# Variances of the second and third norm from ScalarE squares, four buffers of normalised rows, first-norm statistics and weight splits spread over the steps

### What is the reference?

```
x = x + layernorm(attn(layernorm(x)))     # attn: r, k, v by 128x128 weights of x mixed with the token before,
                                          # out_t = A + exp(u + k) * (v * B + cnt),  A = e^-w A + e^k v,  B = e^w B + e^-k
                                          # attn = (sigmoid(r) * out) @ Wo.T
x = x + layernorm(ffn(layernorm(x)))      # softmax over 8 experts (gate_W), the best 2 of them, each silu(x w1) * (x w3) @ w2,
                                          # F = 512, weighted; plus a shared ffn of the same size; each half
```

### What does the change do?

The second norm's variance came from bn_stats and bn_aggr on VectorE. Now ScalarE squares the attention output in PSUM, with the sum over a row accumulated, and adds epsilon; woT has its mean removed, so the mean is zero. The third norm's comes from ScalarE's squares of the residual with the first norm's mean as its bias, since the attention branch adds none to it. The residual on VectorE moves ahead of Aprev, and the routing operations between the mixing ones are placed anew. xf, idx and their semaphores have four buffers for two, taking the space of the expert stage's xs, and the loops are unrolled by four. The first norm's statistics and its power on GpSimd are made for one batch a step instead of in five groups. The weight splits (ScalarE rounds, VectorE subtracts) go from four a step in steps 2 to 6 to three a step in steps 4 to 9, with their loads and the image's write moved behind them (step 10 for 7).

```diff
@@ -196,15 +197,15 @@
-        xf = sb("xf", [P, 2, J, XW])
+        xf = sb("xf", [P, 4, J, XW])
-        st1 = sb("st1", [P, 4 * J, 6])
-        mv1 = sb("mv1", [P, NB * J, 2])
-        veps1, nmean1 = sb("veps1", [P, NB * J]), sb("nmean1", [P, NB * J])
+        st1 = sb("st1", [P, J, 6])
+        mv1 = sb("mv1", [P, J, 2])
+        veps1, nmean1 = sb("veps1", [P, J]), sb("nmean1", [P, NB * J])
-        st3 = sb("st3", [P, J, 6])
-        mv3 = sb("mv3", [P, 2, J, 2])
-        veps3, nmean3 = sb("veps3", [P, 2, J]), sb("nmean3", [P, 2, J])
+        nmean1s = sb("nmean1s", [P, NB * J])
+        var2, var3 = sb("var2", [P, J]), sb("var3", [P, J])
+        veps3, epsc = sb("veps3", [P, J]), sb("epsc", [P, 1])
...
@@ -335,19 +337,12 @@
                 return sh_h[:, n - 2 * E, :], sh_l[:, n - 2 * E, :], raw_w
             return w13h[:, n % E, n // E, :], w13l[:, n % E, n // E, :], raw_w
-        def first_groups(t):
-
-            return {0: [1], 1: [2], 2: [3], 4: [4]}.get(t, []) if isinstance(t, int) else []
-
         def splits(t):
-            if not isinstance(t, int):
-                return ()
-            half = E // 2
-            return range((t - 2) * half, min((t - 1) * half, SPLITS)) if 2 <= t <= 6 else ()
-
-        def group_of(b):
-            return sum(b >= end for _, end in GROUPS)
+            return range((t - 4) * 3, (t - 3) * 3) if isinstance(t, int) and 4 <= t < 4 + SPLITS // 3 else ()
+
+        def tiles_of(small, b):
+            return small[:, b * J:(b + 1) * J] if isinstance(b, int) else small[:, bass.ds(b * J, J)]
...
@@ -401,8 +396,8 @@
             def mix(t, par, half):
                 if isinstance(t, int) and t == MIX_END:
                     load_early(0)
-                if isinstance(t, int) and t in (3, 4, 5):
-                    load_w13(t - 1)
+                if isinstance(t, int) and t in (6, 7, 8):
+                    load_w13(t - 4)
                 c = t - 5
                 if within(c, NB):
...
@@ -513,15 +508,14 @@
                 g.tensor_tensor(nb, nm, rs, ALU.mult).then_inc(done, 1)
                 me.end()
-            def rsqrt1(g):
-                tiles = slice(GROUPS[g][0] * J, GROUPS[g][1] * J)
-                rsqrt(Own(pool, own["pool1"], 1, g, pool_passed), ln1_stats, g + 1,
-                      veps1[:, tiles], nmean1[:, tiles], rstd1[:, tiles], nbias1[:, tiles], ln1_rstd,
-                      tiles.stop - tiles.start)
+            def rsqrt1(b):
+                rsqrt(Own(pool, own["pool1"], 1, b, pool_passed), ln1_stats, b + 1,
+                      veps1[:, :], tiles_of(nmean1, b), tiles_of(rstd1, b), tiles_of(nbias1, b), ln1_rstd, J)
             rsqrt1(0)
-            def step(t, par, half):
+            def step(t, q4, _):
+                par = q4 % 2
                 m, b, r, c, d = t - 2, t - 3, t - 4, t - 5, t - 6
                 def scatter(k, q):
...
@@ -530,11 +524,19 @@
                             xs_d[:, :], bass.IndirectOffsetOnAxis(ap=idx[:, q, k * J + j:k * J + j + 1], axis=0),
                             xf[:, q, j, :], None).then_inc(scattered[q], 16)
+                if within(t, NB) and not early(t, 1):
+                    rsqrt1(t)
                 if within(d, NB):
-                    scatter(1, par)
+                    scatter(1, (q4 - 2) % 4)
                 if within(r, NB):
-                    rsqrt(Own(pool, own["pool3"], 1, r, pool_passed), ln3_stats, r + 1,
-                          veps3[:, par, :], nmean3[:, par, :], rstd3[:, par, :], nbias3[:, par, :], ln3_rstd, J)
+                    tiles = slice(r * J, (r + 1) * J) if isinstance(r, int) else bass.ds(r * J, J)
+                    me = Own(pool, own["pool3"], 1, r, pool_passed)
+                    pool.wait_ge(ln3_stats, r + 1)
+                    pool.sem_inc(pool_passed, 1)
+                    me.did(g.tensor_tensor(rstd3[:, par, :], veps3[:, :], mhalf[:, 0:J], ALU.pow))
+                    me.settle()
+                    g.tensor_tensor(nbias3[:, par, :], nmean1[:, tiles], rstd3[:, par, :], ALU.mult).then_inc(ln3_rstd, 1)
+                    me.end()
                 if within(b, NB):
                     pool.wait_ge(ln2_stats, b + 1)
                     pool.sem_inc(pool_passed, 1)
...
@@ -542,17 +544,15 @@
-                    scatter(0, 1 - par)
+                    scatter(0, (q4 - 1) % 4)
-                for group in first_groups(t):
-                    rsqrt1(group)
-
-            pipeline(pool, NB, 6, step)
+
+            pipeline(pool, NB, 6, step, turn=4)
...
@@ -649,35 +647,56 @@
                      .then_inc(expl_ready, 1)
                 if within(a, NB):
-                    act.wait_ge(ln1_rstd, group_of(a) + 1 if isinstance(a, int) else len(GROUPS))
+                    act.wait_ge(ln1_rstd, a + 1)
                     wait(act, xT_psum, a)
                     act.sem_inc(act_passed, 1)
                     norm(lambda j: xn[:, j, :], xcols(a), tiles_of(rstd1, a), tiles_of(nbias1, a)).then_inc(xn_ready, 1)
                     wait(act, v_psum, a - 1)
                     act.wait_ge(xT_psum, a + 1)
                     s.activation(xT[:, q, 2:T + 2], ps_xT[:, :], ACT.Copy).then_inc(xT_ready, 1)
+                if within(r, NB):
+
+                    act.wait_ge(residual_done, r + 1)
+                    act.sem_inc(act_passed, 1)
+                    for j in range(J):
+                        last = s.activation(an[:, j, :], xcols(r)[:, j, :], ACT.Square, bias=tiles_of(nmean1s, r)[:, j:j + 1],
+                                            scale=D ** -0.5, accum_out=var3[:, j:j + 1])
+                    last.then_inc(squares3, 1)
+                    act.wait_ge(squares3, r + 1)
+                    s.activation(veps3[:, :], var3[:, :], ACT.Identity, bias=epsc[:, 0:1]).then_inc(ln3_stats, 1)
                 for n in splits(t):
                     if n % (E // 2) == 0:
                         act.wait_ge(w13_in[n // (E // 2)], 32 if n == 2 * E else 16)
                         act.sem_inc(act_passed, 1)
                     hi, _, raw_w = weight(n)
                     s.activation(hi, raw_w, ACT.Copy).then_inc(hi_ready, 1)
+                if within(b, NB):
+
+                    act.wait_ge(attn_psum, b + 1)
+                    wait(act, residual_done, b)
+                    act.sem_inc(act_passed, 1)
+                    for j in range(J):
+                        last = s.activation(an[:, j, :], ps_attn[:, j * D:(j + 1) * D], ACT.Square, scale=D ** -0.5,
+                                            accum_out=var2[:, j:j + 1])
+                    last.then_inc(squares2, 1)
+                    act.wait_ge(squares2, b + 1)
+                    s.activation(veps2[:, :], var2[:, :], ACT.Identity, bias=epsc[:, 0:1]).then_inc(ln2_stats, 1)
                 if within(r, NB):
-                    wait_turns(act, scattered, SEL * J * 16, r, par)
+                    wait_turns(act, scattered, SEL * J * 16, r, q4)
                     act.wait_ge(ln3_rstd, r + 1)
                     act.sem_inc(act_passed, 1)
-                    norm(lambda j: xf[:, par, j, 0:D], xcols(r), rstd3[:, par, :], nbias3[:, par, :])\
+                    norm(lambda j: xf[:, q4, j, 0:D], xcols(r), rstd3[:, par, :], nbias3[:, par, :])\
                         .then_inc(xf_ready, 1)
                 if within(b, NB):
-                    wait(act, residual_done, b)
                     act.wait_ge(ln2_rstd, b + 1)
+                    act.sem_inc(act_passed, 1)
                     for j in range(J):
                         last = s.activation(an[:, j, :], ps_attn[:, j * D:(j + 1) * D], ACT.Copy, scale=rstd2[:, j:j + 1])
                     last.then_inc(an_ready, 1)
-            pipeline(act, NB, 5, step)
+            pipeline(act, NB, 5, step, turn=4, head=12)
             act.wait_ge(y_ready, NB)
...
@@ -911,25 +931,26 @@
         def _(dve):
             v = nc.vector
-            stats1 = Own(dve, own["stats1"], NB * J + len(GROUPS), 0)
-
-            def first_stats(g):
-
-                start, stop = GROUPS[g]
-                dve.wait_ge(x_in[g], 16 * (stop - start))
+            def first_stats(b):
+
+                stats1 = Own(dve, own["stats1"], J + 1, b)
+                if isinstance(b, int) and b in X_AT:
+                    start, stop = GROUPS[X_AT[b]]
+                    dve.wait_ge(x_in[X_AT[b]], 16 * (stop - start))
+                    dve.sem_inc(dve_passed, 1)
+                for j in range(J):
+                    stats1.did(v.bn_stats(st1[:, j, :], xcols(b)[:, j, :]))
+                stats1.settle()
+                wait(dve, ln1_rstd, b)
                 dve.sem_inc(dve_passed, 1)
-                for b in range(start, stop):
-                    for j in range(J):
-                        stats1.did(v.bn_stats(st1[:, (b - start) * J + j, :], xcols(b)[:, j, :]))
-                stats1.settle()
-                dve.sem_inc(dve_passed, 1)
-                for n in range((stop - start) * J):
```

(100 more changed lines are left out.)

### What does the profiler show before the change?

One profiled execution on the slowest core, in us unless ns is written; L12 is line 12 of the kernel. 1 busy time (PEld: TensorE's weight loads), 2 busy tenths in 40 slices (PEclk: granted clock), 3 DMA queues, 4 the chain that ended last, 5 costly groups with the idle time before them and its releaser, 6 DMA issues.

```text
span 838.6 us, 16415 instructions
## 1 busy us (share of the span) xinstructions
PE 686.6 (82%) x4587; PEld 584.5 (70%) x4587; DVE 495.4 (59%) x1738; ACT 339.4 (40%) x739; POOL 435.5 (52%) x460
## 2 busy tenths in 40 slices
PE   4555757778663459999999989999899999999992
PEld 2233324334342339999889889999899987888882
DVE  6898977978978453433334334433333338778774
ACT  3454535544452313434333334334334424454452
POOL 4224775887888754666565546666556621111111
PEclk9898887977996579999999999999999999999997
DMA  9223791111111256212888673112722122343331
GB/s 281 82 67 108 267 330 52 56 44 66 45 61 54 95 172 233 54 54 65 285 291 287 228 248 112 54 54 57 267 73 57 48 78 88 111 132 100 113 104 46
DMA packets 82231, 105.16 MB, mean 125 GB/s; under 512 B 16247, under 2 KB 66187, under 8 KB 78746
## 3 DMA queue, kind: packets, MB, share of 16 engines
q1 hardware_dynamic: 63040, 51.42, 20.2%
q0 software_dynamic: 19136, 53.41, 18.6%
q10 hardware_dynamic: 26, 0.01, 0.0%
HBM read 126.64 MB, written 38.83 MB: 197 GB/s over the span
## 4 chain that ended last, share of the span: by engine, by line
PE 56%; DVE 13%; POOL 10%; DMA 9%; issue 9%; ACT 2%; SPq 0%; DVEq 0%; POOLq 0%; ACTq 0%
PE bank L864 13%; PE bank L762 10%; PE bank L764 10%; PE bank L763 10%; POOL xs_rows L529 7%; PE bank L779 6%; DMA w13h<-expert_weights,wcol 5%; DMA xs_rows<-xf,idx 2%; PE bank L787 2%; PE bank L881 2%; PE bank L813 2%; PE bank L788 1%; DVE w13l L1191 1%; DMA w13l<-expert_weights,wcol 1%; POOL rstd L511 1%
## 5 line engine op out<-in xcount | busy, mean ns | idle before, releaser
L580 POOL DMA_INDIRECT ys_rows<-raw,yrow x142 | 141.0, 993 | 136.2 <-ACT raw L708 109.6
L529 POOL DMA_INDIRECT xs_rows<-xf,idx x128 | 140.9, 1101 | 47.5 <-issue 35.1
L511 POOL TENSOR_TENSOR rstd<-veps,mhalf 128x4 f32<-128x4 f32 (+2 forms) x37 | 45.4, 1226 | 156.4 <-DVE nmean L1340 122.3
L695 ACT ACTIVATE xT<-bank 128x512 f32<-128x512 f32 x142 | 85.1, 600 | 94.0 <-PE bank L764 90.6
L1245 DVE TENSOR_TENSOR th<-bank,xT 128x512 f32<-128x512 f32 x72 | 49.8, 692 | 92.2 <-PE bank L764 92.1
L1245 DVE TENSOR_TENSOR ekcnt<-bank,xT 128x512 f32<-128x512 f32 x70 | 48.4, 692 | 90.4 <-PE bank L764 90.3
L762 PE MATMUL bank<-xsTh,w13h 128*128 128x256 f32 x288 | 85.9, 298 | 9.8 <-DMA w13h<-expert_weights,wcol 8.7
L762 PE MATMUL bank<-xsTh,w13l 128*128 128x256 f32 x280 | 82.7, 295 | 2.3 <-DMA w13l<-expert_weights,wcol 2.3
L764 PE MATMUL bank<-xsTh,w13h 128*128 128x256 f32 x288 | 82.0, 285 | 0.0
L763 PE MATMUL bank<-xsTl,w13h 128*128 128x256 f32 x288 | 82.0, 285 | 0.0
L764 PE MATMUL bank<-xsTh,w13l 128*128 128x256 f32 x280 | 79.6, 284 | 0.0
(11 more groups left out here) (170 smaller groups left out, 1631.7 us busy)
## 6 DMA issues: line engine op xcount, KB each, us to landing
xs<-xs_rows SPq DMA_DIRECT2D x71, 130.0 KB, 2.2
stage<-ys_rows SPq DMA_DIRECT2D x16, 512.0 KB, 4.2
x_all<-in_L_attn_x_dram SPq DMA_DIRECT2D x16, 256.0 KB, 5.2
stage<-in_L_ffn_w_e_dram SPq DMA_DIRECT2D x4, 1024.0 KB, 6.2
xfT_batches<-xfT SPq DMA_DIRECT2D x16, 256.0 KB, 2.1
expert_weights<-w13h SPq DMA_DIRECT2D x1, 4096.0 KB, 14.5
expert_weights<-w13l SPq DMA_DIRECT2D x1, 4096.0 KB, 30.0
xfT<-xfT_batches SPq DMA_DIRECT2D x16, 256.0 KB, 2.7
```

The lines of the kernel that those rows point to most:

```text
L511: me.did(g.tensor_tensor(rs, ve, mhalf[:, 0:width], ALU.pow))
L529: pool.indirect_dma_start(xs_d[:, :], bass.IndirectOffsetOnAxis(ap=idx[:, q, k * J + j:k * J + j + 1], axis=0), xf[:, q, j, :], None).then ...
L580: pool.indirect_dma_start(ys_d[:, :], bass.IndirectOffsetOnAxis(ap=yrow[:, at, j:j + 1], axis=0), ys[:, at % 2, j * D:(j + 1) * D], None, ...
L695: s.activation(sg[n], ps_g[n][:, :], ACT.Silu).then_inc(silu_ready, 1)
```

### How fast was the old version?

| | |
|---|---|
| time, median of 3 runs | 835.09 us (833.62 to 836.92) |
| profiled execution | 840.38 us, its span 838.6 us |
| busy over the span | PE 82%, DVE 59%, ACT 40%, POOL 52% |
| mixing stage, busy in 200 to 250 us | PE 35.4, DVE 42.3, ACT 24.5, POOL 40.4 us |
| one on VectorE in 150 to 270 us | scan Aprev 1.21, ekcnt 0.67, residual 0.69, vb 0.68 to 0.73, y 0.68 us |
| the statistics there, four of them | bn_stats 1.16 (attention) and 1.05 us (residual), bn_aggr 0.4 us each; the three small operations behind them 0.2 us each |
| one power of rstd2 on GpSimd there | 1.31 us |
| chain of waits in the first 50 us | attn 2.0, v projection 2.8 us; later transposes 0.9, attn 1.0 us |
| chain there, on VectorE | 16 bn_stats and 16 bn_aggr of a group 3.1 + 1.2, four splits 2.4 us |
| scatter's issue gap on the chain | 0.30 us |
| ScalarE's wait for scatters before xf | 13.8 us in 20 to 130 us, 7.4 in 130 to 290 |

### What did the forecast say?

The prediction took a 17.4 us loop through all engines, above GpSimd's 16.1, to bound the mixing steps; the sixteenth y moved from 263 to 293 us, +30, cut to +25 for overlap: 860 us, between 840 and 873.

### Faster or slower?

Run time went up by 3.0%.

The changed kernel takes 862.02 us (median of 4 runs, 854.61 to 866.27) against 834.76 (4 runs, 833.62 to 836.92): a ratio of 1.0295, interval 1.0251 to 1.0339, so 27 us slower. The profiled execution took 858.88 us, its span 857.0. A run more than 1.5% above the fastest of its kernel counts as slow, and ratios are of fast runs alone.

The account below looks back on a forecast made before the run.

Parts of the forecast that it names:

- the sum: Mixing stage: the loop's waits added to 17.4 us a step, giving +30 us for the kernel, taken as +25.
- a loop through all engines: Mixing stage: residual to y 5.1, TensorE 4.7, xT 0.7, squares 2.0 and 1.85, xf 1.65, an 1.1, hand-overs 0.3 us.
- Its own need: GpSimd in mixing: a power and a product more (1.0 + 0.6 us) raise a step from 14.4 to about 16.1 us.
- The six steps with splits: Mixing steps with weight splits: about 1.5 us more each than 17.4, counted as 6 x 18.5 us.
- the lighter first step: Start of mixing: a little less time, taking the sixteenth y from 297 to 293 us.
- the first y: Start of mixing: the first y comes 4 us sooner, at 29 us.
- the sixteenth: Last y of mixing: near 29 + 9 x 17.4 + 6 x 18.5 = 297, less a little: 293 against 263 us.
- The drain behind it: After the sixteenth y: the scatters keep their 40 us.
- The second norm's squares: ScalarE, before it writes xf and an: four squares of the second norm add 1.85 us to the loop.
- The lighter start: First mixing steps: 2.4 us of splits and 4.3 us of grouped statistics lighter; first y 4 us sooner.
- ScalarE's waits for scatters: ScalarE in mixing: four buffers remove some 20 us of these waits, which lay mostly in GpSimd's shadow.
- The way to the other side: Mixing: squares overlap everything, scatters run at 0.96 us, first scatter 14 us forward, giving 824 us; chance 0.10 faster.

### Why was the prediction right?

It forecast 860 us; measured were 862.02. The main cause it gave is the measured one, but the closeness of the number is in part luck, since errors of the sum offset each other. Point by point:

- **The cause was named: a loop through all engines, closed by ScalarE's squares.** A loop is a chain of waits from one step's y to the next step's y, and its length sets the step. It is the main cause of the measured outcome. In the changed kernel the third norm's squares stand behind xT in ScalarE's order and ahead of xf. The chain of one step, 17.48 us, runs y, attn, v projection, transposes, xT, squares (1.64 us), epsilon (0.30), GpSimd's power (1.05), xf, its transposes, k projection, logits, y. Moving these squares, unchanged, to the place ahead of xT where ScalarE idled 4.1 us a step brought 862.0 to 836.2 us, and putting the third norm's statistics back on VectorE brought 838.4. With both norms' squares undone, and the four buffers and the spread work kept, the kernel took 834.0, as before the change. These three edits also brought TensorE's clock back up: between 95 and 157 us the mean granted clock was 0.64 in the changed kernel and 0.81 to 0.89 in the kernel before and in these three. The clock's own share in the steps with splits was not separated; in the later steps the clock was alike (0.83 against 0.85) and a step still took 17.0 us for 14.9.
- **GpSimd was rightly dropped as the limit.** It had been full before; with the change it waits 1.9 us a step for ScalarE. With the first norm's work grouped again, so that GpSimd did less, the kernel took 865.5 us and the wait grew to 3.6. Its own need, forecast at 16.1 us a step, was 15.6: scatters with issue 11.3, three powers of 1.38, 1.04 and 1.01, two products of 0.38 and 0.20, and 0.3 between dependent ones.
- **The sizes.** A step was forecast at 17.4 us and took 17.0 in the mean. The six steps with splits were forecast at 18.5 and took 19.5 (y at 39.77 to 156.99), with the lower clock above in the last three of them, which was not forecast. That is 6 us more than the sum had; the other nine took 147 us for 157, or for 153 with the lighter first step that the forecast allowed for, and the first y came at 26.8 us for 29. So the sixteenth came at 290.9 for 293. The drain behind it took 39 us for 40. The sum also holds a slip: it gives the split steps 1.5 us more than 17.4, but counts them at 18.5. Its +30 us was cut to +25 for overlap, and measured were +27.
- **One branch was named wrongly.** The sum went from an through the residual, Aprev and ekcnt to y. Putting the residual back behind the two alone gave 865.0 us. A parallel branch of nearly the same length, xf's transposes, the k projection, the logits and the two routing operations ahead of y, held the step: VectorE's idle time ahead of the routing's maximum, waiting for the logits, grew from 4.0 to 15.8 us in seven steps. Only with y also ahead of the routing did the kernel take 837.9 us. The forecast said that y waits for these two routing operations, but its sum holds them only inside the 5.1 us of VectorE's work from residual to y, not as a wait for TensorE.
- **The second norm's squares** were in the sum with 1.85 us, for which it gives no row. Its records come to 1.84 us a step, but on the chain of the split steps they take 1.03, and in the other steps they run beside GpSimd's power for the third norm and are not on it. That path, which the sum left out (0.14 + 1.05 + 0.20 us and hand-overs, 1.8 in all from epsilon to xf), takes as long, so the sum held by luck here. With the third norm's statistics alone back the kernel took 838.4, with both 834.0; in the 4.4 us between them the order on VectorE differs too, and the second norm's squares alone were not undone.
- **The gains.** The lighter start was worth 6 us at the first y, for 4 forecast. ScalarE's waits for scatters, 21.2 us before, are gone, and were indeed in GpSimd's shadow as far as the runs tell: with four buffers and all the spreading but no squares the time was that of before. The four buffers alone were not run.
- **The way to the other side,** 824 us, did not come. Scatters took 1.11 us in the mean as before (1.12), not 0.96, and the first scatter came 3 us sooner, at 71.98 for 75.06, not 14.

The Trainium skill, "Perfetto Trace Analysis", section "Tensor Engine Instruction (MATMUL, LD_WEIGHTS)", says that ScalarE, VectorE and GpSimd are strictly first in, first out. The trace agrees: ScalarE idled 28.6 us in seven steps ahead of xT while the third norm's squares stood behind it. In one of these steps their input, the residual, had ended at 188.79 us and they began at 198.46.

### What carries over to other kernels?

Moving work to an engine that is 40% busy is free only where that engine idles in its own order. Before moving it, write down the loop that crosses one step through every engine's order, with the new operations in it, and compare its length with the fullest engine's work; then look for the wait in the receiving engine's order and put the work in front of that wait. When a loop has two branches of about equal length, undoing one shows nothing, so cut it where they have joined.

### What did the runs show of the hardware?

The mean granted clock of TensorE fell in the changed kernel from 0.84, between the third and the fifth y, to 0.64, between the fifth and the eighth. The stretches are rows of the trace: busy us and count of PE, PEld, DVE, ACT and POOL, then the clock, DMA share and GB/s.

```profile
59.40:95.30 35.90, 21.94 (x88) 13.34 (x88) 26.98 (x93) 23.36 (x78) 20.32 (x21) 0.84 0.51 160
95.30:157.00 61.70, 42.98 (x132) 24.88 (x132) 40.72 (x140) 35.39 (x117) 41.47 (x42) 0.64 0.28 84
175.30:277.20 101.90, 68.32 (x264) 38.53 (x264) 66.93 (x237) 61.71 (x216) 75.29 (x76) 0.83 0.16 56
```

All these stretches but the last have steps with splits, yet a step took 17.9 us in the first and 20.6 in the second. TensorE was busy for 11.0 and 14.3 us a step with the same 44 matmuls. The projections' matmuls took 731 ns in the first and 927 in the second:

```profile
L807 PE MATMUL bank<-xT,mix_w 128*128 128x512 f32 x12 | 7.7, 731 | 0.0
...
L807 PE MATMUL bank<-xT,mix_w 128*128 128x512 f32 x18 | 15.0, 927 | 0.0
```

The clock has two levels, 1.2 and 2.4 GHz, and a mean of 0.64 is mostly the lower one. Before this stretch TensorE had worked in pieces between waits, busy for 21.9 of 35.9 us. The fall goes with the loop: the same 61.7 us had clocks of 0.81 in the kernel before (first row) and 0.89 with the third norm's squares ahead of xT (second), and of 0.67 in both other kernels that took about 865 us.

```profile
95.30:157.00 61.70, 41.74 (x160) 22.79 (x161) 47.21 (x201) 26.39 (x67) 43.46 (x43) 0.81 0.55 196
95.30:157.00 61.70, 38.98 (x165) 22.13 (x163) 48.37 (x172) 42.18 (x139) 49.27 (x50) 0.89 0.49 167
```

The Trainium skill, "TensorE: Matmul & The Clock Gate", section "What's actually happening", says that the lower level is the default and that activity releases it; no run here kept TensorE busy on purpose, with all else equal, to test that.

With TensorE on the loop a lower clock goes with a longer time. The four runs of the changed kernel took 854.6, 858.9, 865.2 and 866.3 us at mean granted clocks of 0.913, 0.898, 0.887 and 0.885. With GpSimd as the limit, in the kernel before, 19 runs lay within 5.6 us (832.03 to 837.61) on one chip and 19 within 6.5 on another. A spread of 11.7 us in four runs can thus be a hint that the limit has moved, though no more: with both norms' squares undone ten runs spread over 8.4.

A square with its row sum is two instructions on ScalarE, the activation (269 ns from PSUM, 390 from SBUF) and a read of the accumulator (204 and 190 ns). The third norm's four with their reads are 2.3 us a step by their records ((10.8 + 5.3) / 7), but these overlap: on the chain all eight take 1.64 us, as long as the four activations of xf (9.9 / 6).
